# First attention of a six-stage decoder: the output projection as three rounded products, and the order of VectorE's work around it

**Trace summary.** How to read it: one execution, slowest core, us unless ns; L and a number is a source line. 1 busy time by engine, 2 the same in 40 slices (tenths; PEclk the granted TensorE clock), 3 DMA queues, 4 the chain that set the end, 5 groups by cost and what they waited for, 6 DMA issues and landing times. The chain is left out here.

```text
span 1174.9 us, 16556 instructions
## 1 busy us (share of the span) xinstructions
PE 1058.0 (90%) x5276; PEld 828.7 (71%) x5276; DVE 716.1 (61%) x1651; ACT 535.6 (46%) x1396; POOL 502.4 (43%) x582
## 2 busy tenths in 40 slices
PE   8789999999699996898999996968998998989995
PEld 3468888888555553576777774756887887877784
DVE  2687585845487874566777646846258267284534
ACT  3235555566366665222222332564465464554324
POOL 1445343432300100355777672749268177184000
PEclk9999999999799999999999998989999999999998
DMA  7000000000300000467431201000000002000001
GB/s 247 1 1 1 2 1 1 1 1 2 101 2 1 1 1 13 108 194 211 106 101 54 72 19 72 1 0 1 1 1 1 1 1 108 2 3 1 1 1 37
DMA packets 37453, 43.22 MB, mean 37 GB/s; under 512 B 20372, under 2 KB 31573, under 8 KB 36727
## 3 DMA queue, kind: packets, MB, share of 16 engines
q1 hardware_dynamic: 37368, 42.16, 12.2%
HBM read 40.98 MB, written 1.18 MB: 36 GB/s over the span
## 5 line engine op out<-in xcount | busy, mean ns | idle before, releaser
L703 POOL TENSOR_SCALAR L_prob<-L_prob,L_rinv 128x128 f32<-128x128 f32 (+1 forms) x256 | 108.7, 437 | 185.1 <-DVE L_rinv L604 184.1
L462 ACT ACTIVATE L_prob<-bank,L_nmx 128x128 f32<-128x128 f32 (+1 forms) x256 | 104.8, 419 | 33.3 <-DVE L_nmx L600 33.1
L278 PE MATMUL bank<-w_hi,L_xh 128*128 128x512 f32 x192 | 90.8, 473 | 20.3 <-DVE L_xl L527 12.9
L1079 ACT ACTIVATE M_silu<-bank 128x512 f32<-128x512 f32 x52 | 31.1, 598 | 162.1 <-PE bank L1050 162.1
L1098 POOL TENSOR_TENSOR M_silu_w<-M_silu,M_spread 128x512 f32<-128x512 f32 x48 | 65.2, 1359 | 70.5 <-issue 29.4
L698 POOL TENSOR_TENSOR L_q_rot<-L_t_cos,L_t_sin 128x512 f32<-128x512 f32 x40 | 51.1, 1278 | 97.8 <-DVEq L576 97.8
L931 DVE TENSOR_REDUCE X_mx<-bank 128x2 f32<-128x512 f32 x128 | 80.3, 683 | 19.5 <-PE bank L861 19.5
L502 ACT ACTIVATE L_probT<-bank 128x384 f32<-128x384 f32 x128 | 62.4, 487 | 53.7 <-PE bank L340 51.5
L912 ACT ACTIVATE X_probT<-bank 128x512 f32<-128x512 f32 x128 | 68.2, 606 | 37.3 <-PE bank L870 37.1
L350 PE MATMUL bank<-L_probT,L_V 128*128 128x256 f32 x256 | 78.2, 388 | 2.6 <-DVE L_outT L656 2.6
L278 PE MATMUL bank<-w_lo,L_xh 128*128 128x512 f32 x192 | 79.0, 412 | 0.0
(11 more groups left out here) (305 smaller groups left out, 2891.8 us busy)
## 6 DMA issues: line engine op xcount, KB each, us to landing
M_spread<-comb_rows SPq DMA_DIRECT2D x16, 384.0 KB, 3.7
wA<-in_L_attn_w_qkv SPq DMA_DIRECT2D x4, 1280.0 KB, 12.6
M_spread<-comb_rows SPq DMA_DIRECT2D x16, 256.0 KB, 5.2
raw_g<-in_L_ffn_wg SPq DMA_DIRECT2D x16, 192.0 KB, 3.3
raw_u<-in_L_ffn_wu SPq DMA_DIRECT2D x16, 192.0 KB, 3.8
raw_d<-in_L_ffn_wd SPq DMA_DIRECT2D x8, 384.0 KB, 5.1
ffn_raw<-in_L_ffn_W SPq DMA_DIRECT2D x3, 1024.0 KB, 7.8
wA<-in_L_attn_Wq SPq DMA_DIRECT2D x4, 512.0 KB, 8.0
```

Source lines behind the costliest of these rows:

```text
L278: m = pe.matmul(b_proj[u % 2][:, :], x[:, kc, i * P:(i + 1) * P], ww, start=(kc == 0 and z == 0), stop=(kc == KC - 1 and z == 2))
L462: m = act.activation(prob[:, n % NPROB, c0:c1], b_score[n % 2][:, c0:c1], ACT.Exp, bias=nmx[:, n % 4, i:i + 1], scale=-1.0, accum_out=rsum ...
L703: m = pool.tensor_scalar(prob[:, n % NPROB, c0:c1], prob[:, n % NPROB, c0:c1], rinv[:, n % 4, i:i + 1], 1.0, ALU.mult, ALU.mult)
```

**Timings so far.**

- time, median of 3: 1173.2 us (1171.68 to 1174.57)
- profiled execution: time, span: 1176.73 us, 1174.9 us
- TensorE busy over the span: 1058.0 us (90%)
- VectorE, ScalarE, GpSimd busy: 716.1, 535.6, 502.4 us
- TensorE busy from 90 to 255 us (batches that also project): 164.1 of 165 us
- TensorE busy from 276 to 294 us (last batch): 18.0 of 18 us
- granted TensorE clock, whole span: 0.969

**Task.**

```python
def _L0_attn_ref(x, Wq, bq, Wk, bk, Wv, bv, Wo, bo):   # H, HKV, HD = 16, 4, 128
    q = _rope((x @ Wq + bq).reshape(B, T, H, HD), cos, sin)
    k = _rope((x @ Wk + bk).reshape(B, T, HKV, HD), cos, sin)
    v = (x @ Wv + bv).reshape(B, T, HKV, HD)
    ...
    scores = jnp.where(mask, jnp.einsum('bgjtd,bjsd->bgjts', q, k) * scale, -jnp.inf)
    out = jnp.einsum('bgjts,bjsd->bgjtd', jax.nn.softmax(scores, axis=-1), v)
    ...
    return out @ Wo + bo
x = _layernorm(x + _L0_attn_ref(x, ...), axis=-1)
```

**Change tried.** In the first attention the output projection is no longer one float32 product for each block of 128 tokens but three rounded ones: high part of the head's output x high part of Wo, high x low, low x high. ScalarE's copy out of PSUM now writes the rounded high part, and VectorE makes the low part from the same PSUM bank; the semaphore that lets TensorE go on (`outT_ready`) is now raised by VectorE. ScalarE makes the high part of Wo and GpSimd the low part, each in four pieces of 4 heads: two pieces at the end of the first projection, two inside the loop over heads (slots 3 and 7 for high, 4 and 8 for low). In VectorE's slot the reciprocal of head n-1 stands ahead of the low part of head n-3. The second attention computes as before; there the reciprocal also moves ahead of the gated product.

```diff
--- before.py
+++ after.py
@@ -155,7 +155,9 @@
         q_rot = sb("q_rot", [P, 3, 512])
         prob = sb("prob", [P, NPROB, 384])
         probT = sb("probT", [P, 2, 384])
-        outT = sb("outT", [P, 2, T])
+        outT = sb("outT", [P, 2, T], F32 if gated else F32R)
+        outT_lo = None if gated else sb("outT_lo", [P, 2, T], F32R)
+        wo_high, wo_low, outT_hi_ready = sem("wo_high"), sem("wo_low"), sem("outT_hi_ready")
         nmx = sb("nmx", [P, 4, 2])
         rsum = sb("rsum", [P, 4, 2])
         rinv = sb("rinv", [P, 4, 2])
@@ -355,13 +357,22 @@
                 def output(n):
                     b, h = n // HQ, n % HQ
                     pe.wait_ge(outT_ready, n + 1)
-                    if n == 0:
+                    if n == 0 and gated:
                         w.wait_o(pe)
                     if h == 0 and b >= 1:
                         pe.wait_ge(y_read, b)
+                    if not gated and n < HQ and h % 4 == 0:
+                        pe.wait_ge(wo_low, h // 4 + 1)
                     for i in range(TPB):
-                        m = pe.matmul(b_y[:, i * C:(i + 1) * C], outT[:, n % 2, i * P:(i + 1) * P], w.wo[:, h, :],
-                                      start=(h == 0 and i == 0), stop=(h == HQ - 1), skip_group_check=True)
+                        o = outT[:, n % 2, i * P:(i + 1) * P]
+                        if gated:
+                            terms = ((o, w.wo[:, h, :]),)
+                        else:
+                            terms = ((o, w.wo_hi(h)), (o, w.wo_lo[:, h, :]),
+                                     (outT_lo[:, n % 2, i * P:(i + 1) * P], w.wo_hi(h)))
+                        for z, (o, wo) in enumerate(terms):
+                            m = pe.matmul(b_y[:, i * C:(i + 1) * C], o, wo, start=(h == 0 and i == 0 and z == 0),
+                                          stop=(h == HQ - 1 and z == len(terms) - 1), skip_group_check=True)
                     m.then_inc(y_done, 1)
 
                 w.wait_x(pe)
@@ -464,10 +475,16 @@
                                            accum_out=rsum[:, n % 4, i:i + 1])
                     m.then_inc(exp_done, 1)
 
+                def wo_high_part(z):
+                    w.wait_o(act)
+                    act.activation(w.wo_hi4(z), w.wo[:, 4 * z:4 * z + 4, :], ACT.Copy).then_inc(wo_high, 1)
+
                 high_part(0)
                 for k in range(NSTEP):
                     if not gated and k % 2 == 0 and k // 2 < len(w.late):
                         w.high(act, w.late[k // 2])
+                    if not gated and k in (NQ - 1, NQ + 1):
+                        wo_high_part((k - NQ + 1) // 2)
                     project(0, k)
                     for m in first_gates(k):
 
@@ -504,7 +521,9 @@
                         act.wait_ge(out_done, n - 2)
                         if n >= 5:
                             act.wait_ge(y_done, n - 4)
-                        act.activation(outT[:, (n - 3) % 2, :], b_out[:, 0:T], ACT.Copy).then_inc(outT_ready, 1)
+                        act.activation(outT[:, (n - 3) % 2, :], b_out[:, 0:T], ACT.Copy).then_inc(outT_hi_ready, 1)
+                    if not gated and n in (3, 7):
+                        wo_high_part(2 + n // 4)
                     if n < NH:
                         exps(n)
                     for b, k in late(n):
@@ -647,6 +666,13 @@
 
                     for b in x_at(n):
                         low_part(b)
+                    if 1 <= n < NH + 1:
+                        inverse(n - 1)
+                    if not gated and 3 <= n < NH + 3:
+                        a = n - 3
+                        dve.wait_ge(outT_hi_ready, a + 1)
+                        dve.tensor_tensor(outT_lo[:, a % 2, :], b_out[:, 0:T], outT[:, a % 2, :].bitcast(F32),
+                                          ALU.subtract).then_inc(outT_ready, 1)
                     if gated and LAG + 1 <= n < NH + LAG + 1:
                         a = n - LAG - 1
                         dve.wait_ge(out_done, a + 1)
@@ -655,8 +681,6 @@
                         dve.wait_ge(gate_ready, a // 2 + 1)
                         dve.scalar_tensor_tensor(outT[:, a % 2, :], gateT[:, a // 2 % GATE_PAIRS, a % 2, :], 1.0,
                                                  b_out[:, 0:T], ALU.add, ALU.mult).then_inc(outT_ready, 1)
-                    if 1 <= n < NH + 1:
-                        inverse(n - 1)
                     for b, k in early(n):
                         project(b, k)
                     for b, k in late(n):
@@ -704,10 +728,17 @@
                                                1.0, ALU.mult, ALU.mult)
                     m.then_inc(prob_ready, 1)
 
+                def wo_low_part(z):
+                    pool.wait_ge(wo_high, z + 1)
+                    pool.tensor_tensor(w.wo_lo[:, 4 * z:4 * z + 4, :], w.wo[:, 4 * z:4 * z + 4, :],
+                                       w.wo_hi4(z).bitcast(F32), ALU.subtract).then_inc(wo_low, 1)
+
                 if gated:
                     pool.memset(eps[:, :], QK_EPS).then_inc(eps_ready, 1)
                 for k in range(NSTEP):
                     rope(0, k)
+                    if not gated and k in (NQ, NQ + 2):
+                        wo_low_part((k - NQ) // 2)
                     if not gated and k % 2 and k // 2 < len(w.late):
                         w.low(pool, w.late[k // 2])
                 for n in range(NH + LAG + 6):
@@ -715,6 +746,8 @@
                         normalise(n - 1)
                     for b, k in steps_at(n):
                         rope(b, k)
+                    if not gated and n in (4, 8):
+                        wo_low_part(1 + n // 4)
                     if gated:
                         dense.pool(pool, n - LAST, projected)
 
@@ -1976,6 +2009,7 @@
 
         cm.sim = sim = sb("sim", [P, NT, T])
         kth = sb("kth", [P, NT, 8])
+        cm.early_at = next_address(nc)
         cm.early = early = sb("early", [P, 1024])
         cm.gam = gam = sb("gam", [P, 4])
         cm.sig = sb("sig", [P, NT, T])
@@ -2144,6 +2178,11 @@
 
             tmp0.close()
             w0.wo, w0.bo = wo0, brow[:, 3072:3072 + C]
+            w0.wo_lo = nc.alloc_sbuf_tensor_at("wo0_lo", [P, HQ, C], F32R, offset=cm.wA_at + 4 * 6144)
+            wo0_hi = nc.alloc_sbuf_tensor_at("wo0_hi", [P, 12, C], F32R, offset=cm.w1_hi_at + 6 * PART)
+            wo0_hi_last = nc.alloc_sbuf_tensor_at("wo0_hi_last", [P, 4, C], F32R, offset=cm.early_at)
+            w0.wo_hi4 = lambda z: wo0_hi[:, 4 * z:4 * z + 4, :] if z < 3 else wo0_hi_last[:, :, :]
+            w0.wo_hi = lambda h: wo0_hi[:, h, :] if h < 12 else wo0_hi_last[:, h - 12, :]
             w0.bias = brow
             w0.cosw = lambda qk, i: rope[:, 2 * qk, i, :]
             w0.sinw = lambda qk, i: rope[:, 2 * qk + 1, i, :]
```

**After the run.** The kernel needs nearly the same time, 0.28% more.

The changed kernel took 1177.12 us (median of 20 runs, 1173.18 to 1184.53), the kernel before 1173.53 us (median of 20, 1171.68 to 1179.43): a ratio of 1.0028, 95% interval 1.0016 to 1.0040. It is slower by about 3.5 us, where 4 us faster had been forecast.

What follows compares the result with a forecast made beforehand. TensorE was taken as the bound in first-attention slots that project the next batch. Gross gain 8.7 us, less 2, 2 and 0.5, gave net 4.2 us: 1169.0 us, range 1163.5 to 1174.5.

Steps and rivals of the forecast that it cites:

- The gain of the products: First attention's output projection: six rounded products take 0.69 to 0.72 us in place of 0.87; gross gain 8.7 us.
- 42 heads beside projection work: Heads of the first attention where TensorE is the bound: 0.165 us gained each, 6.9 us.
- 22 at 0.08 us: The other heads, where maximum, reciprocal and normalisation follow closely: only 0.08 us a head comes through, 1.8 us.
- In projecting slots slack takes that up: VectorE runs about 1.3 us later in each first-attention slot; where the next batch is projected, slack absorbs it.
- the two low parts of Wo on GpSimd: Two pieces inside the first attention's loop, about 2.8 us each, push a normalisation late by perhaps 1 us each, 2 us.
- The stalls where projections stop: Where projections stop in each of three batches, late maxima stall TensorE by about 0.7 us, 2 us in all.
- The longer tail: The longer tail costs 0.5 us.
- The way to slower that was named: Six weight loads don't hide, products gain nothing; later VectorE stalls softmax in some slots: about 1178 us; slower, chance 0.10.

**Why the prediction was wrong.**

A step is the time from the start of one head's scores to that of the next; step n begins with head n. The low part is VectorE's difference between a head's output in PSUM and ScalarE's rounded copy of it.

**Main cause.** The low part stands ahead of the projection work in VectorE's order and waits for ScalarE's copy, which comes at the end of a slot. That holds VectorE late in every slot that also projects, and extra work in such a slot, VectorE's layer norm or GpSimd's piece of Wo, then stalls TensorE. With the low part moved behind the projection step, nothing else changed, the kernel took 0.9972 of the time of the kernel before (95% interval 0.9951 to 0.9994) where the change took 1.0028, and the 63 steps between the scores of the first and the last head took 7.0 us less (219.1 against 226.1 us; an estimated 2.6 us of it is TensorE's clock, see below). It takes both kinds of extra work to outweigh the gain: with the low part where the change has it, but without the pieces of Wo in the loop, the kernel took 0.9980 (0.9961 to 1.0000).

**The gain of the products: right in total, partly by luck.** Forecast were 0.115 to 0.12 us for a rounded product of 256 columns and 8.7 us in all. Measured were 0.117 us, 0.16 us a head beside projection work (4.33 to 4.17 us) and 0.13 us without it (2.50 to 2.37 us), 8.2 us in all: the 63 steps before, 222.5 us, less the 216.0 us of a kernel without the low part (the high part used twice in its place, so the same number of products), of which 1.7 us was a stall over a piece of Wo (222.5 - (216.0 - 1.7)). But the forecast counted 42 heads beside projection work at 0.165 us and 22 at 0.08 us. The traces have the output projection beside projection work in 32 steps, which gave 4.9 us and not 6.9, and in 27 others among the 63, which gave 3.3 us and not 1.8. The two errors nearly cancel.

**"In projecting slots slack takes that up": the step that failed.** The forecast held that a VectorE late by 1.3 us costs nothing where the next batch is projected. That was so in a plain slot, which runs at 4.17 us. Where VectorE comes to the layer norm it was 2.3 us later and not 1.3 (2.53 after 0.20 us behind the start of the scores). The forecast did not ask what the slack had been there for. After the end of each batch VectorE also does a layer norm, 3 us in one slot and 1.7 us in the next, and before the change these fitted in, since VectorE ran ahead: steps 21, 22, 37 and 38 were at 4.33 us like all others. After it they took 5.2 to 5.3 us, 4.4 us above the pace together. The sum had no term for it. Without low part and wait they ran at 4.17 us; with the wait left in and the work of the low part left out they took 5.03 us.

**The pieces of Wo in the loop: right cause, size too small.** 2 us were forecast for the two low parts of Wo on GpSimd; steps 6, 7 and 10, which take the delay of the two pieces, cost 5.2 us (7.00 + 5.23 + 5.53 - 3 x 4.17). Without those pieces all three ran at 4.17 us. Two things were missed. Of the 5.2 us an estimated 1.7 us is TensorE's clock: it was granted 0.57 over the 4 us behind the 2.06 us wait of step 6, so 4 x 0.43. A second kernel bears this out: with the reciprocal behind the low part TensorE waited 1.89 us at the same place, the clock stayed at 1.00, and steps 6 and 7 took 10.5 us together in place of 12.2. And the price depends on where VectorE is: with the wait alone left in, steps 6 and 10 cost 2.8 us, without the low part step 6 cost 1.7 us, and with the low part moved leaving the pieces out gained 0.4 us (219.1 to 218.7 us).

**The smaller terms.** The stalls where projections stop were forecast at 0.7 us each and measured at 0.4 (2.78 against 2.38 us), 1.2 us in all in place of 2. Steps 53 and 54 cost 0.95 us over the kernel without low part; in the kernel without pieces of Wo in the loop, which has the same order of work there, they cost 0.05 us, and the difference is again the clock (0.54 from 276 to 279 us). The longer tail was forecast at 0.5 us and came to 0.7: from the start of the last head's scores to the first matmul of the next stage 15.05 us after 14.36.

**The sum with the measured terms:** 8.2 - 4.4 - 5.2 - 1.2 - 0.95 - 0.7 = -4.3 us, against a median 3.6 us slower. It holds for the two profiled executions, with 2.6 us for the clock in it that no other profile shows; without these it is -1.7, so the nearness to the medians is not to be leaned on. The two large misses are the 4.4 us for which the forecast had no term and the pieces of Wo, 3.2 us too small, of which an estimated 1.7 us is the clock.

**The way to slower that was named** (weight loads that don't hide, so the products gain nothing) was not what happened: the six products of a head started 0.117 us apart, as forecast. Its other half, that a late VectorE stalls the softmax chain in some slots, was what happened, and it alone was enough. So the 1178 us named for that way lie near the 1177.1 us measured by luck: half of its mechanism did not occur.

**How much is the wait and how much the work.** The 63 steps took 216.0 us with neither, 221.2 with VectorE's wait for ScalarE's copy alone, 226.1 with both: 5.2 us for the wait, and 4.9 for the 0.42 us of work on top, of which about 2.6 are the two falls of the clock (an estimate: 1.7 and 0.9), which a single profile of each kernel can't price better. The reciprocal's place ahead of the low part was right: with it behind, the steps without projection took 3.13 us for 2.38 and the kernel 1198.7 us. Open is how often the clock falls behind these stalls. It fell in the one profile of the changed kernel, and not in those of the others, in which TensorE waited 1.47, 1.47 and 1.89 us in step 6. In step 53 the length of the wait does not tell the two cases apart: it was 1.91 us in the changed kernel, where the clock fell, and 1.73 to 1.92 us in the kernel before and in the five other kernels with the reciprocal ahead, where it did not.

**What to carry to other kernels.**

When a change makes an engine later in every turn of a loop, plain turns can hide the whole price: look for the turns in which that engine has extra work (a layer norm, a piece of a weight, the end of a phase), and ask how late it may be there. In an engine's program order an operation that waits for the end of the turn belongs behind the work that is ready at its beginning, if its reader can wait; and the link of the tightest chain (here the reciprocal) belongs ahead of it. A cost in such a loop is not a number of its own: the same pieces of Wo cost 0.4, 1.7, 2.8 or 5.2 us, by how late VectorE ran (an estimated 1.7 of the 5.2 us is the clock).

**What the runs showed of the hardware.**

- A VectorE operation with both inputs in SBUF was held up by a GpSimd operation: the rotary product, recorded from 97.05 us, took 1.87 us and ended 0.54 us after GpSimd's 2.39 us piece of Wo (95.99 to 98.38 us), where it takes 0.69 us otherwise. At the second piece in the loop it took 1.44 us. The bias add, with one input in PSUM, took its usual 0.68 us during either piece. GpSimd's next operation, the first half of a normalisation, took 1.33 us in place of 0.37. So the two pieces in the loop held VectorE by 1.2 and 0.75 us, besides GpSimd itself. The Trainium skill, page "SBUF — State Buffer", section "SBUF: two separate sides", says that a VectorE operation with two SBUF inputs and a GpSimd operation that reads SBUF lock each other out for a whole instruction; this trace agrees.
- TensorE's granted clock fell from 1.00 to 0.57 over 4 us (near the lower of its levels, 1.2 of 2.4 GHz) after a stretch of 5 us in which TensorE had been busy for 2.94 us, and was back at 1.00 from 105 us. While it lasted, rounded products of 256 columns started 0.21 us apart, not 0.12. The Trainium skill, page "TensorE: Matmul & The Clock Gate", section "HAM oscillation — how this bites in real kernels", tells of a kernel in which longer waits, for transfers, bring the lower rate back. The trace agrees that the rate can fall behind a wait, here of 2.06 us. But it need not: in the kernel without low part a wait of 1.47 us in the same place did not do it, and in step 53 it fell behind a wait of 1.91 us and, with the pieces of Wo left out, not behind one of 1.92 us, though TensorE had been busy for 3.10 and 3.08 us in the 5 us up to the end of the wait.
- Six weight loads of rounded tiles hid behind products of 256 columns: the products started 0.117 us apart in a stream, about half of the 0.23 us for 512 columns. Float32 records of 256 columns, two to a product, start 0.217 us apart (0.87 us for four).
